# A transformer layer on eight cores: attention walked by query blocks in place of head pairs, with other work interleaved

## The chip, the cores and the metric

The kernel runs on the 8 cores of one Trainium2 chip, one batch element of x on each core, with no exchange between cores. The metric is the device time of the slowest core in microseconds.

## The reference

```python
def attn(X):                       # 16 heads of 64, S = 2048, D = 1024
    q, k, v = split(X @ Wq + bq), split(X @ Wk + bk), split(X @ Wv + bv)
    scores = einsum('bhqd,bhkd->bhqk', q, k) / sqrt(64)
    scores = where(causal, scores, -inf)
    return merge(einsum('bhqk,bhkd->bhqd', softmax(scores), v)) @ Wo + bo
def ffn(x):                        # hidden 3072, int32 weights times 1/127
    return (silu(x @ wg.T) * (x @ wu.T)) @ wd.T
x = x + layernorm(attn(layernorm(x)))
x = x + layernorm(ffn(layernorm(x)))
```

## The kernel before

Each core normalizes and transposes sixteen tiles of 128 rows of x, projects the first half of V and head pair 0 of Q and K, and then walks attention over eight head pairs, each with its four query blocks of 512 columns. A unit of attention is one key tile against one query block: two score matmuls, one exponential on ScalarE, two matmuls with V. The projections of the next pair (and of the second half of V) are spread between the units as fill work; in the last pair the fill is the output projection of the first four row tiles. After a group of units (one pair, one query block), VectorE copies one output bank and ScalarE the other; the denominators go through DRAM to be spread, inverted and broadcast. Then the output projection, the second layer norm and the gate/up units follow, and last the down projection, which runs alone. All five engines follow one list of events, each in its order; PSUM banks 0 to 3 hold scores, 4 and 5 the outputs, 6 and 7 the fill work.

Of the kernel before, what the change touches and what calls it, by code (L numbers as in the profile page):

```python
# [6 lines left out]
F32 = mybir.dt.float32  # L7
# [12 lines left out]
NHC = FF // 128  # L20
EPS = 1e-5
# [6 lines left out]

UNITS = []
GROUP_END = {}  # L30
GROUP_BEGIN = {}
for _c in range(ND):
    for _b in range(NB):
        _kts = list(range(4 * _b, 4 * _b + 4)) + list(range(4 * _b))
        for _kt in _kts:
            _off = max(0, 128 * (_kt - 4 * _b))
            if _kt == _kts[0]:
                GROUP_BEGIN[len(UNITS)] = 4 * _c + _b
            if _kt == _kts[-1]:
                GROUP_END[len(UNITS)] = 4 * _c + _b  # L40
            UNITS.append((_c, _b, _kt, _off, 512 - _off))
NU = len(UNITS)
PER_PAIR = NU // ND


def is_diag(u):
    return UNITS[u][2] >= 4 * UNITS[u][1]


def fill_of(c):  # L50

    pieces = []
    if c < ND - 1:
        for w, si in [("q", 0), ("q", 1), ("q", 2), ("q", 3), ("k", 0), ("k", 1), ("k", 2), ("k", 3)]:
            for i in range(4):
                pieces.append(("qk", w, c + 1, si, i))
            if (w, si) == ("k", 1):
                pieces.append(("nrm", "q", c + 1))
        if c < 4:
            for j in range(4 * c, 4 * c + 4):  # L60
                for i in range(4):
                    pieces.append(("v", 1, j, i))
        end = 0.90 if c < 4 else 0.78
        placed = [(end * (i + 1) / len(pieces), p) for i, p in enumerate(pieces)]
        placed += [(0.84 if c >= 4 else 0.75, ("nrm", "k", c + 1)), (0.89, ("bnd", c + 1)),
                   (0.95, ("bias", c + 1))]
        out, held = [], []
        for t, p in sorted(placed, key=lambda x: x[0]):
            if p[0] in ("qk", "v"):
                out.append((t, p))  # L70
                if p[-1] == 3:
                    out += [(t, h) for h in held]
                    held = []
            elif out and out[-1][1][0] in ("qk", "v") and out[-1][1][-1] != 3:
                held.append(p)
            else:
                out.append((t, p))
        return out
    for j in range(4):
        for h in range(2):  # L80
            for i in range(4):
                pieces.append(("wo", j, h, i))
            if h == 1:
                pieces.append(("lnz", j))
                if j >= 1:
                    pieces.append(("lnx", j - 1))
                if j >= 2:
                    pieces.append(("sq", j - 2))
    return [(0.60 + 0.39 * (i + 1) / len(pieces), p) for i, p in enumerate(pieces)]


def attention_walk():

    due = {}
    for c in range(ND):
        lo = c * PER_PAIR
        cost = [0.2 + 0.00167 * UNITS[u][4] for u in range(lo, lo + PER_PAIR)]
        total = sum(cost)
        todo = fill_of(c)
        done = 0.0  # L100
        for i in range(0, PER_PAIR, 2):
            u = lo + i
            done += cost[i] + cost[i + 1]
            yield ("score", u)
            yield ("score", u + 1)
            if u >= 1 and is_diag(u - 1):
                yield ("mask", u - 1)
            if u >= 4:
                yield ("av", u - 4)
                yield ("av", u - 3)  # L110
                if u - 3 in GROUP_END:
                    g = GROUP_END[u - 3]
                    yield ("fin", g)
                    due.setdefault(u + 6, []).append(("recip", g))
                    due.setdefault(u + 14, []).append(("scale", g))
            if is_diag(u):
                yield ("mask", u)
            for ev in due.pop(u, []):
                yield ev
            while todo and todo[0][0] <= done / total + 1e-9:  # L120
                yield todo.pop(0)[1]
    if is_diag(NU - 1):
        yield ("mask", NU - 1)
    for u in range(NU - 4, NU):
        yield ("av", u)
    yield ("fin", GROUP_END[NU - 1])
    left = [ev for u in sorted(due) for ev in due[u]]
    for ev in left:
        yield ev
# [13 lines left out]
def post_walk():

    n = 0

    def wo(j):
        for h in range(2):
            for i in range(4):
                yield ("wo", j, h, i)  # L150
        yield ("lnz", j)
        yield ("lnx", j - 1)
        yield ("sq", j - 1)

    yield ("sq", 2)
    yield ("yn", 0)
    yield ("yn", 1)
    yield from wo(4)
    yield ("recip", 31)
    yield ("t2", 0)  # L160
    yield ("t2", 1)
    yield ("yn", 2)
    yield ("yn", 3)
    yield from wo(5)
    yield ("t2", 2)
    yield ("t2", 3)
    yield ("yn", 4)
    yield from wo(6)
    yield ("scale", 31)
    for j in range(7, NJ):  # L170
        yield ("t2", j - 3)
        yield ("yn", j - 2)
        yield from wo(j)
        yield ("gu", n)
        n += 1
    yield ("t2", NJ - 3)
    yield ("yn", NJ - 2)
    yield ("lnx", NJ - 1)
    yield ("sq", NJ - 1)
    yield ("gu", n)  # L180
    yield ("t2", NJ - 2)
    yield ("yn", NJ - 1)
    yield ("gu", n + 1)
    yield ("t2", NJ - 1)
    n += 2
    while n < len(GU_ORDER):
        yield ("gu", n)
        n += 1


def full_walk():

    for ev in attention_walk():
        if ev not in (("recip", 31), ("scale", 31)):
            yield ev
    yield from post_walk()


def build_program():
# [46 lines left out]
    s_bv = sbuf("s_bv", 1024, F32, "bv")
    s_bo = sbuf("s_bo", 1024, F32, "bo")
    s_cst = sbuf("s_cst", 640, BF16, "cst")
    s_stg = sbuf("s_stg", 1024, BF16, "stg")
    s_junk = sbuf("s_junk", 1024, BF16, "junk")  # L250
    s_small = sbuf("s_small", 624, F32, "small")

    s_x0 = sbuf("s_x0", 6144, F32, "p")
    s_h = sbuf("s_h", 49152, BF16, "v")
    s_gu = sbuf("s_gu", 8192, BF16, "p")
    s_xa = sbuf("s_xa", 4096, F32, "xt", 16384)
    s_xb = sbuf("s_xb", 8192, F32, "v", 16384)
    s_z = sbuf("s_z", 2048, F32, "q2")
    s_wdt = [sbuf("s_wd%d" % i, 1024, BF16, w, off) for i, (w, off) in enumerate(
        [("oab", 8192), ("oab", 10240), ("r", 0), ("r", 2048)]  # L260
        + [("wv", 2048 * k) for k in range(4)]
        + [("wqk", 8192), ("wqk", 10240), ("bv", 0), ("bv", 2048), ("bo", 0), ("bo", 2048)]
        + [("q2", 2048 * k) for k in range(4)]
        + [("xt", 2048 * k) for k in range(6)])]
# [953 lines left out]
```

## Time and profile before

| | before |
|---|---|
| median of 3 runs (range) | 1058.6 us (1056.9 to 1061.5) |
| profiled execution, time / span of slowest core | 1059.9 us / 1058.3 us |
| TensorE busy | 980.0 us (93%) |
| ScalarE busy | 485.1 us (46%) |
| VectorE busy | 381.2 us (36%) |
| GpSimd busy | 206.2 us (19%) |
| TensorE's share of the chain that ended last | 80% |

The span is the time from the first to the last instruction on the slowest core; an engine's busy time is the union of its instructions. Attention runs from about 92 to 490 us in the trace, the last gate/up units end near 885 us, and the down projection ends the kernel.

### The profile page before, as it was taken

How to read it: one execution, taken by the hardware profiler on the slowest of the kernel's cores; microseconds unless marked ns; L12 is line 12 of the kernel's file. 1: busy time of each engine (PE TensorE's matmuls, PEld its weight loads, DVE VectorE, ACT ScalarE, POOL GpSimd, SP SyncE). 2: the span in 40 equal slices, each digit the busy share in tenths (PEclk: the TensorE clock that was granted, in tenths of full speed). 3: DMA queues.
4: the chain of work that ended last, by engine and by line, in shares of the span. 5: the costliest groups of instructions: out<-in, count | busy, mean ns of one | idle time of the engine just before them, and what ended most of it. 6: DMA issues, size and time to landing. Idle time of an engine off the chain costs nothing.

```text
span 1058.3 us, 16241 instructions; the slowest of 8 cores (1050.7 to 1058.3 us)
## 1 busy us (share of the span) xinstructions
PE 980.0 (93%) x4952; PEld 420.3 (40%) x4952; DVE 381.2 (36%) x713; ACT 485.1 (46%) x586; POOL 206.2 (19%) x401
## 2 busy tenths in 40 slices
PE   2898999999988989788899999999999999999996
PEld 1443333333333333233444444444444444444442
DVE  1634444444453444356566121221221212222222
ACT  2665777777788788976555311111111111010111
POOL 2562111111111112205544200000000000111110
PEclk9999999999999999999899999999999999999999
DMA  8615101010132111511932443333333220223321
GB/s 213 211 20 92 41 22 42 22 42 22 42 62 42 32 31 33 170 32 25 248 127 81 77 93 60 60 60 60 60 60 50 42 38 1 100 88 111 105 95 60
DMA packets 35057, 76.06 MB, mean 72 GB/s; under 512 B 12768, under 2 KB 12896, under 8 KB 34720
## 3 DMA queue, kind: packets, MB, share of 16 engines
q0 software_dynamic: 11728, 35.66, 17.7%
q1 hardware_dynamic: 22816, 39.20, 11.2%
q8 instruction: 45, 0.74, 0.3%
q10 hardware_dynamic: 432, 0.17, 0.1%
q14 instruction: 36, 0.29, 0.1%
HBM read 87.33 MB, written 14.94 MB: 97 GB/s over the span
## 4 chain that ended last, share of the span: by engine, by line
PE 80%; issue 6%; ACT 6%; DVE 3%; DMA 3%; POOL 2%; ACTq 0%; POOLq 0%; DVEq 0%; SPq 0%
PE ps L678 16%; PE ps L654 15%; PE ps L661 15%; PE ps L595 10%; PE ps L476 8%; PE ps L575 6%; PE ps L632 5%; ACT s_p L738 5%; PE ps L464 4%; DMA s_wv<-wv 2%; DVE s_small L800 1%; PE ps L516 1%; DMA s_x<-x 1%; POOL s_small L973 0%; DVE s_v L815 0%
## 5 line engine op out<-in xcount | busy, mean ns | idle before, releaser
L738 ACT ACTIVATE s_p<-ps,s_small 128x1024 bf16<-128x1024 f32 (+1 forms) x320 | 295.9, 985 | 80.6 <-PE ps L575 78.4
L654 PE MATMUL ps<-s_xt,s_gu 128*128 128x512 bf16 x768 | 181.4, 379 | 2.7 <-ACT s_stg L780 2.7
L661 PE MATMUL ps<-s_xt,s_gu 128*128 128x512 bf16 x768 | 181.4, 379 | 0.0
L780 ACT ACTIVATE s_stg<-ps 128x512 bf16<-128x512 f32 x96 | 57.1, 595 | 240.7 <-PE ps L654 240.7
L678 PE MATMUL ps<-s_wd,s_h 128*128 128x512 bf16 x768 | 165.9, 379 | 0.0
L950 DVE TENSOR_TENSOR s_h<-s_stg,ps 128x512 bf16<-128x512 bf16 x96 | 66.1, 688 | 262.0 <-PE ps L661 238.5
L595 PE MATMUL ps<-s_p,s_v 128*128 128x512 bf16 (+3 forms) x640 | 145.1, 349 | 4.3 <-DVE s_oab L900 2.1
L476 PE MATMUL ps<-s_xt,s_wqk 128*128 128x512 bf16 x512 | 128.3, 379 | 0.0
L575 PE MATMUL ps<-s_q,s_k 64*128 64x512 bf16 (+3 forms) x640 | 96.0, 349 | 23.8 <-ACT s_p L738 23.0
L654 PEld LDWEIGHTS ps<-s_xt,s_gu 128*128 128x128 bf16 x768 | 75.0, 98 | 92.9 <-issue 3.2
L678 PEld LDWEIGHTS ps<-s_wd,s_h 128*128 128x128 bf16 x768 | 75.1, 98 | 90.6
L661 PEld LDWEIGHTS ps<-s_xt,s_gu 128*128 128x128 bf16 x768 | 75.1, 98 | 90.6
L788 ACT ACTIVATE s_xs<-s_xs,s_small 128x1024 f32<-128x1024 f32 x16 | 18.4, 1148 | 152.7 <-POOL s_small L977 152.7
L595 PEld LDWEIGHTS ps<-s_p,s_v 128*128 128x128 bf16 x640 | 50.7, 97 | 81.8 <-issue 50.8
L464 PE MATMUL ps<-s_wv,s_xt 128*128 128x512 bf16 x256 | 68.5, 404 | 7.5 <-DVE s_v L815 5.2
L972 POOL TENSOR_SCALAR s_small<-s_small 128x1 f32<-128x1 f32 x48 | 22.9, 478 | 244.9 <-DVE s_small L803 242.3
L476 PEld LDWEIGHTS ps<-s_xt,s_wqk 128*128 128x128 bf16 x512 | 48.6, 98 | 51.7 <-issue 1.1
L990 POOL TENSOR_TENSOR s_q<-s_q 128x512 bf16<-128x512 bf16 x32 | 34.0, 1063 | 176.7 <-DVE s_q L877 176.0
L575 PEld LDWEIGHTS ps<-s_q,s_k 64*128 64x128 bf16 x640 | 25.9, 93 | 98.5 <-issue 97.1
L1002 POOL DMA_DIRECT2D s_gu<-wgu x24 | 13.0, 543 | 223.1 <-PE ps L661 222.5
L867 DVE TENSOR_TENSOR s_p<-s_p,s_cst 128x256 bf16<-128x256 bf16 x128 | 36.7, 301 | 54.7 <-ACT s_p L738 54.4
L990 POOL TENSOR_TENSOR s_q<-s_k 128x512 bf16<-128x512 bf16 x32 | 33.2, 1039 | 93.4 <-DVE s_k L877 92.6
(77 smaller groups left out, 699.5 us busy)
## 6 DMA issues: line engine op xcount, KB each, us to landing
s_gu<-wgu POOLq DMA_DIRECT2D x24, 512.0 KB, 5.1
s_xs<-x SPq DMA_DIRECT2D x16, 512.0 KB, 4.1
s_r<-inv SPq DMA_DIRECT2D x64, 128.0 KB, 2.8
y<-s_xs SPq DMA_DIRECT2D x16, 512.0 KB, 2.9
s_x<-x SPq DMA_DIRECT2D x12, 512.0 KB, 9.6
s_wd<-wd POOLq DMA_DIRECT2D x24, 256.0 KB, 5.9
s_wqk<-wqk POOLq DMA_DIRECT2D x8, 512.0 KB, 5.6
s_xb<-x POOLq DMA_DIRECT2D x8, 512.0 KB, 8.3
```

Of the source, the lines that this page charges most:

```text
L464: m = pe.matmul(bank(b), xt(j // 4, kc, 128 * (j % 4), 128), s_wv[:, 512 * kc:512 * (kc + 1)], start=(kc == 0), stop=(kc == ND - 1))
L476: m = pe.matmul(bank(b), wqk_at(c, w)[:, 128 * kc:128 * (kc + 1)], xt(si, kc, 0, 512), start=(kc == 0), stop=(kc == ND - 1))
L575: m = pe.matmul(bank(2 * (u % 2) + i)[:, 0:w], k_at(c)[64 * i:64 * i + 64, 128 * kt:128 * (kt + 1)], q_at(c)[64 * i:64 * i + 64, 512 * b + ...
L595: m = pe.matmul(bank(4 + i)[:, off:512], v_at(kt, c)[:, 64 * i:64 * i + 128], p_at(u)[:, 512 * i:512 * i + w], start=(u in GROUP_BEGIN), s ...
L632: m = pe.matmul(bank(b), q_at(c)[:, 128 * j:128 * (j + 1)], wo_at(c)[:, 512 * h:512 * (h + 1)], start=(c == 0), stop=(c == ND - 1))
L654: m = pe.matmul(bank(bg), s_gu[:, 2048 * (hc % 4) + 128 * kc: 2048 * (hc % 4) + 128 * (kc + 1)], xt(si, kc, 0, 512), start=(kc == 0), stop ...
L661: m = pe.matmul(bank(bg + 1), s_gu[:, 2048 * (hc % 4) + 1024 + 128 * kc: 2048 * (hc % 4) + 1024 + 128 * (kc + 1)], xt(si, kc, 0, 512), sta ...
L678: m = pe.matmul(bank(b), h_at(hc, 128 * j, 128), s_wdt[hc][:, 512 * h:512 * (h + 1)], start=(hc == 0), stop=(hc == NHC - 1))
L738: act.activation(dst, src, AF.Exp, bias=nB[:, c:c + 1], scale=QSCALE).then_inc(m_ex, 1)
L780: act.activation(s_stg[:, 512 * (k % 2):512 * (k % 2 + 1)], bank(bg), AF.Silu, bias=0.0, scale=1.0 / 127.0).then_inc(m_si, 1)
L950: v.tensor_tensor(h_at(hc, 512 * si, 512), s_stg[:, 512 * (k % 2):512 * (k % 2 + 1)], bank(bg + 1), ALU.mult).then_inc(m_h, 1)
L990: g.tensor_mul(s_q2[:, 2048 * (i % 2) + 512 * si:2048 * (i % 2) + 512 * (si + 1)], src, src).then_inc(m_sq, 1)
```

## The change

The units are ordered by query block first and by head pair inside. Q, K and V are projected block by block: only blocks 0 and 1 of pairs 0 to 3, eight tiles of x, eight tiles of V's first half and four of its second stand ahead of attention; the rest is fill work of query blocks 0 to 2. All of K stays in SBUF, the Q/K weights are loaded three times, and the transposed x is held for two blocks only. The last query block has the output projection of row tiles 0 to 11 with its layer norms and transposes as fill, and twenty gate/up units (ten hidden tiles, first two blocks); their weights are loaded a second time for the other two blocks. V is kept at 130 columns per pair of heads with two columns of ones. VectorE makes both copies of the output banks. The bound under the exponential comes from a power on GpSimd and one matmul per block and four pairs, no longer from Ln and Exp on ScalarE. x1 is read back from DRAM for all sixteen tiles, not for twelve.

The core of the diff (the bodies of the engines follow the new list of events):

```diff
-for _c in range(ND):
-    for _b in range(NB):
+for _b in range(NB):
+    BLOCK_FIRST.append(len(UNITS))
+    for _c in range(ND):
...
+EARLY = 10
+GU_LOADS = list(range(NHC)) + list(range(EARLY))
+GU_ORDER = [(n, hc, si) for n, hc in enumerate(range(EARLY)) for si in range(2)]
...
+def prologue():
+    for j in range(5):
+        if j < 4:
+            yield ("st", j)
+        if j >= 1:
+            yield ("xn", j - 1)
+        if j >= 2:
+            yield ("t1", j - 2)
+    yield from v(0, 0)
...
+    units = []
+    for j in range(16):
+        at = len(units)
+        if j < 12:
+            units += [[("wo", j, h, i) for i in range(4)] for h in range(2)]
+        else:
+            units += [gu(j - 12)]
+        end = len(units)
+        if j < 12:
+            add(end, ("lnz", j))
+        if 1 <= j <= 12:
+            add(end, ("lnx", j - 1))
+        if 2 <= j <= 13:
+            add(end, ("sq", j - 2))
+        if 3 <= j <= 14:
+            add(end, ("yn", j - 3))
+            add(end, ("x2l", j + 1))
+        if 4 <= j <= 15:
+            add(end, ("t2", j - 4))
+    units += [gu(n) for n in range(4, 2 * EARLY)]
...
-            elif ev[0] == "fin":
-                g = ev[1]
-                act.wait_ge(m_av, G_LAST[g] + 1)
...
-                act.copy(oab(g, 1), bank(5)).then_inc(m_ob, 1)
...
                 v.tensor_copy(oab(g, 0), bank(4)).then_inc(m_oa, 1)
+                v.tensor_copy(oab(g, 1), bank(5)).then_inc(m_ob, 1)
...
-                act.activation(dst, src, AF.Exp, bias=nB[:, c:c + 1], scale=QSCALE).then_inc(m_ex, 1)
+                act.activation(dst, src, AF.Exp, bias=nB[:, ND * b + c:ND * b + c + 1],
+                               scale=QSCALE).then_inc(m_ex, 1)
```

## Rows read from the trace of the kernel before

**Rows 1.** Busy time by window: start:end, us, busy by engine, TensorE's clock, DMA, GB/s.

```profile
0.00:132.00 132.00, 103.40 (x573) 45.35 (x573) 55.63 (x127) 75.08 (x82) 47.87 (x107) 1.00 0.46 116
132.00:476.00 344.00, 313.39 (x1703) 117.82 (x1700) 154.00 (x335) 273.82 (x320) 60.28 (x68) 1.00 0.18 46
476.00:582.00 106.00, 97.56 (x514) 45.94 (x513) 66.67 (x101) 60.54 (x75) 53.73 (x116) 0.95 0.43 120
...
1010.00:1058.00 48.00, 38.67 (x180) 17.32 (x177) 12.47 (x17) 5.74 (x5) 5.16 (x17) 0.96 0.21 77
```

**Rows 2.** TensorE's waits over the span: us in total, times, the longest.

```profile
PE ps L575 <- ACT s_p L738: 23.0, 49, 0.8
PE ps L516 <- ACT s_xn L702: 20.0, 5, 13.5
PE ps L516 <- ACT s_xn L764: 6.7, 4, 3.6
```

**Rows 3.** The tile of output copies: ns min/median/max, first and last start.

```profile
L900 DVE COPY s_oab<-ps x32: 684/692/693, 93.0 to 489.4; 128x512 f32<-128x512 f32 x32
```

More of the change, by code:

```diff
@@ L20 @@
 NHC = FF // 128
+NG = NB * ND
 EPS = 1e-5
@@ L92, in attention_walk @@
-def attention_walk():
-    due = {}
[L95 to L123, printed above, removed]
+    return UNITS[u][2] >= 4 * UNITS[u][0]
@@ new lines @@
+EARLY = 10
+GU_LOADS = list(range(NHC)) + list(range(EARLY))
+GU_ORDER = [(n, hc, si) for n, hc in enumerate(range(EARLY)) for si in range(2)]
+GU_ORDER += [(n, n, si) for n in range(EARLY, EARLY + 4) for si in range(3)]
+GU_ORDER += [(n, n, 3) for n in range(EARLY, EARLY + 4)]
+GU_ORDER += [(n, n, si) for n in range(EARLY + 4, NHC) for si in range(NB)]
+GU_ORDER += [(NHC + hc, hc, si) for hc in range(EARLY - 4) for si in (2, 3)]
+GU_ORDER += [(NHC + hc, hc, si) for si in (2, 3) for hc in range(EARLY - 4, EARLY)]
@@ new lines, with qk, v, squares @@
+GU_END = {}
+SI_END = {}
+for _n, (_ld, _hc, _si) in enumerate(GU_ORDER):
+    GU_END[_ld] = _n + 1
+    SI_END[_si] = _n + 1
+FIRST_TWO = max(SI_END[0], SI_END[1])
+def qk(b, c):
+    return [("qk", w, b, c, i) for w in "qk" for i in range(4)]
+def v(half, j):
+    return [("v", half, j, i) for i in range(4)]
+def squares(b, quad):
+    return [("sqr", b, quad, w, i) for i in range(4) for w in "qk"]
+def norms(b, quad):
+    return [("nrm", b, quad, "q"), ("nrm", b, quad, "k"), ("cell", b, quad)]
@@ new lines, in wo, with gu @@
+def wo(j):
+    return [("wo", j, h, i) for h in range(2) for i in range(4)] + [("lnz", j)]
+def gu(n):
+    return [("gu", n, i) for i in range(8)]
+COST = {"qk": 0.44, "v": 0.44, "wo": 0.44, "gu": 0.44, "t1": 0.9, "t2": 0.9, "nrm": 0.3, "bnd": 0.2}
+def prologue():
[7 more added lines that the diff above has]
+    yield from v(0, 0)
+    yield ("t1", 3)
+    yield from v(0, 1)
+    yield from v(0, 2)
+    yield ("st", 4)
+    yield from v(0, 3)
+    yield ("xn", 4)
+    yield ("st", 5)
+    yield from qk(0, 0)[:4]
+    yield ("xn", 5)
+    yield ("st", 6)
+    yield from qk(0, 0)[4:]
+    sq = squares(0, 0)
+    yield from sq[0:2]
+    yield ("t1", 4)
+    yield ("xn", 6)
+    yield ("st", 7)
+    yield ("t1", 5)
+    yield ("xn", 7)
+    yield from qk(0, 1)
+    yield from sq[2:4]
+    yield ("t1", 6)
+    yield ("t1", 7)
+    for j in range(4, 8):
+        yield from v(0, j)
+    yield from qk(1, 0)
+    yield from qk(0, 2)
+    yield from sq[4:6]
+    yield from qk(1, 1)
+    yield from qk(0, 3)
+    yield from sq[6:8]
+    yield from qk(1, 2)
+    yield from norms(0, 0)
+    yield from qk(1, 3)
+    yield ("bnd", 0, 0)
+    for j in range(4):
+        yield from v(1, j)
@@ new lines, in beside, with halves_of, fill_of, add @@
+def beside(units, side):
+    out = []
+    for n, u in enumerate(units):
+        out += side.get(n, []) + u
+    for n in sorted(side):
+        if n >= len(units):
+            out += side[n]
+    return out
+def halves_of(b, c):
+    return [qk(b, c)[:4], qk(b, c)[4:]]
+def fill_of(b, half):
+    side = {}
+    def add(n, *events):
+        side.setdefault(n, []).extend(events)
+    if (b, half) == (0, 0):
+        order = [(0, 4), (1, 4), (0, 5), (1, 5), (0, 6), (0, 7), (1, 6), (1, 7)]
+        units = [u for bc in order for u in halves_of(*bc)]
+        sq = squares(0, 1)
+        for i, n in enumerate((2, 6, 10, 12)):
+            add(n, *sq[2 * i:2 * i + 2])
+        add(0, *[("xl", j) for j in range(8, 12)])
+        for i in range(4):
+            add(8 + 2 * i, ("st", 8 + i))
+        add(12, ("xn", 8))
+        add(14, ("xn", 9))
+        add(14, *norms(0, 1))
+        add(16, ("bnd", 0, 1))
+        return beside(units, side)
+    if b < 3:
+        nxt = (0, 1) if (b, half) == (0, 0) else (b, 1) if half == 0 else (b + 1, 0)
+        if (b, half) == (0, 1):
+            units = [v(1, j) for j in range(4, 8)] + [v(0, j) for j in range(8, 12)]
+            for i in range(4):
+                add(i, ("t1", 8 + i), ("xl", 12 + i))
+            add(0, ("xn", 10))
+            add(1, ("xn", 11))
+            add(4, ("st", 12))
+            add(6, ("st", 13))
+        elif (b, half) == (1, 0):
+            units = halves_of(2, 0) + halves_of(2, 1) + [v(1, 8)] + halves_of(2, 2) + [v(1, 9)] + halves_of(2, 3)
+            add(1, ("xn", 12))
+            add(2, ("xn", 13), ("st", 14))
+            add(4, ("t1", 12), ("st", 15))
+            add(5, ("xn", 14))
+            add(7, ("t1", 13))
+            add(8, ("xn", 15))
+        elif (b, half) == (1, 1):
+            units = halves_of(2, 4) + halves_of(2, 5) + [v(1, 10)] + halves_of(2, 6) + [v(1, 11)] + halves_of(2, 7)
+            add(2, ("t1", 14))
+            add(4, ("t1", 15))
+        else:
+            units = [v(half, 12 + i) for i in range(4)]
+            for i in range(4):
+                units += halves_of(3, 4 * half + i)
+            if half == 0:
+                add(2, ("x2l", 0), ("x2l", 1))
+            else:
+                add(6, ("wol",), ("bol",))
+        n = len(units)
+        for i, e in enumerate(squares(*nxt)):
+            add(i // 2 * (n // 2) // 4, e)
+        add(n * 5 // 8, *norms(*nxt))
+        add(n * 7 // 8, ("bnd",) + nxt)
+        return beside(units, side)
+    units = []
[3 more added lines that the diff above has]
+            units += [[("wo", j, h, i) for i in range(4)] for h in range(2)]
+        else:
+            units += [gu(j - 12)]
[12 more added lines that the diff above has]
+    units += [gu(n) for n in range(4, 2 * EARLY)]
+    add(0, ("x2l", 2), ("x2l", 3))
+    for n in range(4):
+        add(8 + 4 * n, ("gul", n))
+    for i, e in enumerate(squares(3, 1)):
+        add(i // 2, e)
+    add(5, *norms(3, 1))
+    add(7, ("bnd", 3, 1))
+    return beside(units, side)
@@ new lines, in paced, with attention @@
+def paced(events, end):
+    total = sum(COST.get(e[0], 0.0) for e in events)
+    done = 0.0
+    out = []
+    for e in events:
+        done += COST.get(e[0], 0.0)
+        out.append((end * done / total, e))
+    return out
+INV_STEPS = (2, 3, 3, 3)
+SCALE_STEPS = (5, 7, 7, 7)
+def attention():
+    due = {}
+    for b in range(NB):
+        todo = []
+        lo, hi = BLOCK_FIRST[b], BLOCK_FIRST[b + 1]
+        mid = (lo + hi) // 2
+        spans = [(lo, mid, 0), (mid, hi, 1)] if b < 3 else [(lo, hi, 0)]
+        for first, last, half in spans:
+            todo = paced(fill_of(b, half), 0.97)
+            total = sum(0.2 + 0.00126 * UNITS[u][4] for u in range(first, last))
+            done = 0.0
+            for u in range(first, last, 2):
+                done += sum(0.2 + 0.00126 * UNITS[k][4] for k in (u, u + 1))
+                yield ("score", u)
+                yield ("score", u + 1)
+                for k in (u - 2, u - 1):
+                    if k >= 0 and is_diag(k):
+                        yield ("mask", k)
+                if u >= 4:
+                    yield ("av", u - 4)
+                    yield ("av", u - 3)
+                    if u - 3 in GROUP_END:
+                        g = GROUP_END[u - 3]
+                        yield ("fin", g)
+                        due.setdefault(u + 2 * INV_STEPS[g // ND], []).append(("recip", g))
+                        due.setdefault(u + 2 * SCALE_STEPS[g // ND], []).append(("scale", g))
+                yield from due.pop(u, [])
+                while todo and todo[0][0] <= done / total + 1e-9:
+                    yield todo.pop(0)[1]
+            assert not todo
@@ L143, in post_walk @@
[L143 to L188, printed above, removed]
@@ L191, in full_walk, with post, step @@
[L191 to L196, printed above, removed]
+    yield ("fin", NG - 1)
+    for u in sorted(due):
+        yield from due[u]
+def post():
+    n = 2 * EARLY
+    def step(k):
+        return gu(n + k)
+    yield ("post",)
+    yield from step(0)
+    yield ("recip", NG - 1)
+    yield from step(1)
+    yield from step(2)
+    yield ("scale", NG - 1)
+    yield from step(3)
+    for i in range(8):
+        j = 12 + i
+        if j < NJ:
+            yield from wo(j)
+        if 1 <= i <= 4:
+            yield ("lnx", j - 1)
+        if 2 <= i <= 5:
+            yield ("sq", j - 2)
+        if 3 <= i <= 6:
+            yield ("yn", j - 3)
+        if 4 <= i <= 7:
+            yield ("t2", j - 4)
+        yield from step(4 + i)
+    for k in range(n + 12, len(GU_ORDER)):
+        yield from gu(k)
@@ new lines @@
+WALK = list(prologue()) + [("start",)] + list(attention()) + list(post())
+QK_NO = {}
+V_NO = {}
+SQ_NO = {}
+NRM_NO = {}
+DIAG_NO = {}
+BANK = {}
+_sq = 0
+_fill = 0
+_stage = 0
+for _e in WALK:
+    if _e[0] == "qk" and _e[4] == 3:
+        QK_NO[_e[1:4]] = len(QK_NO) + 1
+    if _e[0] == "v" and _e[3] == 3:
+        V_NO[_e[1:3]] = len(V_NO) + 1
+    if _e[0] == "sqr":
+        _sq += 1
+        SQ_NO[_e[1:4]] = _sq
+    if _e[0] == "nrm":
+        NRM_NO[_e[1:4]] = len(NRM_NO) + 1
+    if _e[0] == "mask":
+        DIAG_NO[_e[1]] = len(DIAG_NO) + 1
+    if _e[0] in ("start", "post"):
+        _stage += 1
+        _fill = 0
+    _key = None
+    if _e[0] in ("qk", "v", "wo") and _e[-1] == 0:
+        _key = _e[:-1]
+    elif _e[0] in ("t1", "t2", "nrm", "bnd"):
+        _key = _e
+    elif _e[0] == "gu" and _e[2] in (0, 4):
+        _key = ("gu", _e[1], _e[2] // 4)
+    if _key is not None:
+        if _stage == 0:
+            BANK[_key] = _fill % 8
+        elif _stage == 1:
+            BANK[_key] = 6 + _fill % 2
+        elif _key[0] == "gu":
+            BANK[_key] = _fill % (4 if _key[1] < 2 * EARLY + 12 else 8)
+        elif _key[0] == "wo":
+            BANK[_key] = 4 + _key[2]
+            _fill -= 1
+        else:
+            BANK[_key] = 6 + _key[1] % 2
+            _fill -= 1
+        _fill += 1
@@ L248, in build_program @@
[L248 to L258, printed above, removed]
-    s_wdt = [sbuf("s_wd%d" % i, 1024, BF16, w, off) for i, (w, off) in enumerate(
[L260 to L264, printed above, removed]
+    s_cst = sbuf("s_cst", 516, BF16, "cst")
@@ new lines, in build_program @@
+    s_small = sbuf("s_small", 512, F32, "small")
+    s_x0 = sbuf("s_x0", 4096, F32, "p")
+    s_wo = sbuf("s_wo", 8192, BF16, "wv")
+    s_x2 = sbuf("s_x2", 4096, F32, "xt")
+    s_gu = sbuf("s_gu", 8192, BF16, "wqk")
+    s_z = sbuf("s_z", 2048, F32, "xs")
+    s_yn = sbuf("s_yn", 2048, BF16, "xs", 8192)
+    s_stg = sbuf("s_stg", 1024, BF16, "xs", 12288)
+    s_junk = sbuf("s_junk", 1024, BF16, "xs", 14336)
+    s_bo = sbuf("s_bo", 1024, F32, "bv")
+    s_h = [sbuf("s_h%d" % i, 2048, BF16, w, off) for i, (w, off) in enumerate(
+        [e for c in range(ND) for e in (("k", 4096 * c), ("v", 4160 * c))]
+        + [("p", 4096 * i) for i in range(7)] + [("q2", 0)])]
@@ L266, in build_program @@
+    s_wdt = [sbuf("s_wd%d" % i, 1024, BF16, w, off) for i, (w, off) in enumerate(
+        [("wv", 2048 * i) for i in range(8)] + [("q2", 4096), ("q2", 6144)]
+        + [("xs", 2048 * i) for i in range(4)] + [("bv", 0), ("bv", 2048)]
+        + [("q", 2048 * i) for i in range(8)])]
     IDT = s_cst[:, 0:128]
@@ L538, in pe_prog @@
-        pe.wait_ge(m_cst, 16)
-        for j in range(NJ):
-            head_t(j)
-            if 1 <= j <= 13:
-                head_v(j - 1)
-            if j >= 5 and j % 2 == 1:
-                head_qk("qk"[j // 2 % 2], j // 4 - 1)
-        head_qk("q", 3)
-        head_qk("k", 3)
-        head_v(13)
-        norms("q", 0, fbank())
-        n["f"] += 1
-        head_v(14)
-        norms("k", 0, fbank())
-        n["f"] += 1
-        head_v(15)
-        bound_row(0, fbank())
-        n["f"] += 1
@@ L587, in pe_prog @@
                 if u in GROUP_BEGIN:
-                    pe.wait_ge(m_ve, VE0 if c < 4 else 2 * VE0)
-                    pe.wait_ge(m_vo, NJ)
+                    pe.wait_ge(m_ve, max(V_NO[c // 4, j] for j in range(4 * b, 4 * b + 4)))
+                    if u == 0:
+                        pe.wait_ge(m_vo, 1)
                 for i in range(2):
-                    if u in GROUP_BEGIN and g > 0:
-                        pe.wait_ge((m_oa, m_ob)[i], g)
-                    elif u in GROUP_BEGIN:
-                        claim(4 + i)
-                    m = pe.matmul(bank(4 + i)[:, off:512], v_at(kt, c)[:, 64 * i:64 * i + 128],
-                                  p_at(u)[:, 512 * i:512 * i + w],
+                    if u in GROUP_BEGIN and u > 0:
+                        pe.wait_ge((m_oa, m_ob)[i], GROUP_BEGIN[u])
+                    claim(4 + i)
+                    m = pe.matmul(bank(4 + i)[:, off:512], v_at(kt, c, i), p_at(u)[:, 512 * i:512 * i + w],
                                   start=(u in GROUP_BEGIN), stop=(u in GROUP_END),
@@ new lines, in pe_prog @@
+                bk_ = BANK[ev[:-1]]
+                ld = wqk_load_of(b, c)
+                if i == 0:
+                    claim(bk_)
+                    pe.wait_ge(m_wqk[ld % 3], 16 * (ld // 3 + 1))
+                    pe.wait_ge(m_xc, 4 * b + 4)
+                for kc in (2 * i, 2 * i + 1):
+                    m = pe.matmul(bank(bk_), wqk_at(ld, w)[:, 128 * kc:128 * (kc + 1)], xt(b, kc, 0, 512),
+                                  start=(kc == 0), stop=(kc == ND - 1))
+                if i == 3:
+                    m.then_inc(m_qp, 1)
+                    bank_free[bk_] = (m_qe, QK_NO[w, b, c])
+            elif ev[0] == "v":
+                half, j, i = ev[1:]
+                bk_ = BANK[ev[:-1]]
+                if i == 0:
+                    claim(bk_)
+                    pe.wait_ge(m_wv[half], 16)
+                    pe.wait_ge(m_xc, j + 1)
+                for kc in (2 * i, 2 * i + 1):
+                    m = pe.matmul(bank(bk_), xt(j // 4, kc, 128 * (j % 4), 128),
+                                  s_wv[:, 4096 * half + 512 * kc:4096 * half + 512 * (kc + 1)],
+                                  start=(kc == 0), stop=(kc == ND - 1))
+                if i == 3:
+                    m.then_inc(m_vp, 1)
+                    bank_free[bk_] = (m_ve, V_NO[half, j])
+            elif ev[0] == "t1":
+                j = ev[1]
+                bk_ = BANK[ev]
+                claim(bk_)
+                pe.wait_ge(m_xn, j + 1)
+                transposes(xn_at(j), bk_, m_xt)
+                bank_free[bk_] = (m_xc, j + 1)
+            elif ev[0] == "nrm":
+                b, quad, w = ev[1:]
+                bk_ = BANK[ev]
+                claim(bk_)
+                pe.wait_ge(m_sq, SQ_NO[b, quad, w])
+                for i in range(4):
+                    o = 2048 * (w == "k") + 512 * i
+                    m = pe.matmul(bank(bk_)[32 * i:32 * (i + 1), :], ONES[:, 0:32], s_q2[:, o:o + 512],
+                                  start=True, stop=True, tile_position=(0, 32 * i),
+                                  skip_group_check=True)
+                m.then_inc(m_np, 1)
+                bank_free[bk_] = (m_nx, NRM_NO[ev[1:]])
+            elif ev[0] == "bnd":
+                b, quad = ev[1:]
+                h = 2 * b + quad
+                bk_ = BANK[ev]
+                claim(bk_)
+                pe.wait_ge(m_bc, h + 1)
+                pe.matmul(bank(bk_)[:, 0:4], ONES, bndb[:, 4 * (h % 2):4 * (h % 2) + 4], start=True, stop=True,
+                          skip_group_check=True).then_inc(m_bp, 1)
+                bank_free[bk_] = (m_nb, h + 1)
+            elif ev[0] == "post":
+                for b in range(4):
+                    bank_free[b] = (m_ex, NU)
+                bank_free[4] = (m_oa, NG)
+                bank_free[5] = (m_ob, NG)
@@ L615, in pe_prog @@
             elif ev[0] == "wo":
                 j, h, i = ev[1:]
[L617 to L623 removed]
+                bk_ = BANK[ev[:-1]]
                 if i == 0:
[L625 removed]
+                    claim(bk_)
                     if h == 0 and j % 4 == 0:
[L627 removed]
+                        pe.wait_ge(m_on, 2 * ND * (j // 4 + 1))
@@ L628, in pe_prog @@
                     if j == 0 and h == 0:
-                        for k in range(3):
-                            pe.wait_ge(m_wo[k], 16)
+                        pe.wait_ge(m_wo, 16)
                 for c in (2 * i, 2 * i + 1):
-                    m = pe.matmul(bank(b), q_at(c)[:, 128 * j:128 * (j + 1)],
-                                  wo_at(c)[:, 512 * h:512 * (h + 1)],
+                    m = pe.matmul(bank(bk_), q_at(j // 4, c, 128 * (j % 4), 128),
+                                  s_wo[:, 1024 * c + 512 * h:1024 * c + 512 * (h + 1)],
@@ L668, in pe_prog @@
-        pe.wait_ge(m_wd, 16 * NHC)
+                k, i = ev[1:]
+                ld, hc, si = GU_ORDER[k]
+                w = i // 4
+                bk_ = BANK["gu", k, w]
+                if i == 0:
+                    pe.wait_ge(m_gu[ld % 4], 16 * (ld // 4 + 1))
+                    pe.wait_ge(m_yc, 4 * si + 4)
+                if i % 4 == 0:
+                    claim(bk_)
+                for kc in (2 * (i % 4), 2 * (i % 4) + 1):
+                    m = pe.matmul(bank(bk_), gu_at(ld, w, kc), q_at(si, kc),
+                                  start=(kc == 0), stop=(kc == ND - 1))
@@ L677, in pe_prog @@
                 for hc in range(NHC):
-                    m = pe.matmul(bank(b), h_at(hc, 128 * j, 128),
+                    if j == 0 and h == 0 and hc in (0, 16, 20):
+                        pe.wait_ge(m_wd, 16 * {0: 16, 16: 20, 20: 24}[hc])
+                    m = pe.matmul(bank(b), s_h[hc][:, 128 * j:128 * (j + 1)],
                                   s_wdt[hc][:, 512 * h:512 * (h + 1)],
@@ new lines, in pool_prog @@
+        for ev in WALK:
+            if ev[0] == "st":
+                j = ev[1]
+                g.wait_ge(m_var, j + 1)
+                if j >= 4:
+                    g.wait_ge(m_xn, j - 3)
+                step(g.tensor_copy(mx1[:, j:j + 1], mean_at(j)))
+                rsigma(j, lncell(j, 1), var_at(j), mean_at(j), EPS, lncell(j, 2), m_rs)
+            elif ev[0] == "sqr":
+                b, quad, w, i = ev[1:]
+                c = 4 * quad + i
+                g.wait_ge(m_qe, QK_NO[w, b, c])
+                last = 2 * b + quad - 1
+                if i == 0 and last >= 0:
+                    g.wait_ge(m_np, NRM_NO[last // 2, last % 2, w])
+                src = q_at(b, c) if w == "q" else k_at(c, 512 * b, 512)
+                o = 2048 * (w == "k") + 512 * i
+                g.tensor_mul(s_q2[:, o:o + 512], src, src).then_inc(m_sq, 1)
+            elif ev[0] == "cell":
+                b, quad = ev[1:]
+                h = 2 * b + quad
+                g.wait_ge(m_nx, max(NRM_NO[b, quad, "q"], NRM_NO[b, quad, "k"]))
+                step(g.tensor_tensor(rt[:, 0:1], qn[:, h:h + 1], km[:, h:h + 1], ALU.mult))
+                step(g.tensor_tensor(rt[:, 1:2], rt[:, 0:1], half_, ALU.pow))
+                if h >= 2:
+                    g.wait_ge(m_bp, h - 1)
+                g.tensor_scalar(bndb[:, 4 * (h % 2):4 * (h % 2) + 4], PICK, rt[:, 1:2], None,
+                                ALU.mult).then_inc(m_bc, 1)
+            elif ev[0] == "qk" and ev[1] == "k" and ev[4] == 3 and ev[2] >= 1:
+                b, c = ev[2:4]
+                ld = wqk_load_of(b, c)
+                if ld + 3 < 3 * ND:
+                    g.wait_ge(m_qp, QK_NO["k", b, c])
+                    wqk_load(ld + 3)
+            elif ev[0] == "wol":
+                g.wait_ge(m_vp, 2 * NJ)
+                g.dma_start(s_wo[:].rearrange("p (k n) -> p k n", k=ND),
+                            dWo[:].rearrange("k p n -> p k n")).then_inc(m_wo, 16)
+            elif ev[0] == "x2l":
+                j = ev[1]
+                if j < 2:
+                    g.wait_ge(m_qp, QK_NO["k", 2, ND - 1])
+                    g.wait_ge(m_vp, V_NO[1, 11])
+                elif j < 4:
+                    g.wait_ge(m_qp, 2 * NB * ND)
+                    g.wait_ge(m_vp, 2 * NJ)
+                else:
+                    g.wait_ge(m_yn, j - 3)
+                    g.wait_ge(m_xs[j % 4], 16 * (j // 4))
+                x_again(j)
+            elif ev[0] == "gul":
+                g.wait_ge(m_qp, 2 * NB * ND)
+                g.wait_ge(m_xt, NJ)
+                gu_load(ev[1])
@@ L1146, in sp_prog @@
                 gather(ev[1])
-            elif ev[0] == "lnx" and ev[1] >= 4:
+            elif ev[0] == "xl":
+                sp.wait_ge(m_xn, ev[1] - 3)
+                x_load(ev[1])
+            elif ev[0] == "bol":
+                sp.wait_ge(m_ve, 2 * NJ)
+                sp.dma_start(s_bo[:], dBo).then_inc(m_bo, 16)
+            elif ev[0] == "lnx":
                 x1_store(ev[1])
-        def x1_again(j):
-            sp.wait_ge(m_xs[j - 4], 16)
-            sp.wait_ge(m_yo[j % 4], 16 * (j // 4))
-            sp.dma_start(x_at(j), dX1[128 * j:128 * (j + 1), :]).then_inc(m_xr[j % 4], 16)
+        for j in range(4):
+            x1_again(j)
         for j in range(NJ):
             sp.wait_ge(m_y, j + 1)
-            sp.dma_start(dY[128 * j:128 * (j + 1), :], x_at(j)).then_inc(m_yo[j % 4], 16)
+            sp.dma_start(dY[128 * j:128 * (j + 1), :], x2_at(j)).then_inc(m_yo[j % 4], 16)
             if j >= 1 and j + 3 < NJ:
@@ L1161, in sp_prog @@
             sp.wait_ge(m_yo[i], 64)
-    DIAG_NO = {}
-    for u in range(NU):
-        if is_diag(u):
-            DIAG_NO[u] = len(DIAG_NO) + 1
-    G_LAST = {g: u for u, g in GROUP_END.items()}
     with nc.Block() as blk:
@@ L1208 @@
     consts[:, 384:512] = 1.0
-    consts[:, 512:640] = -0.125
+    for i in range(4):
+        consts[32 * i, 512 + i] = -0.125
     nc = build_program()
```

732 lines of the change are left out of this document (231 added, 501 removed).

## The prediction

> TensorE bounds this kernel: it is busy 980.0 us of the 1058.3 us span, and the change gives it the same matrix products. So the question is its 78 us of idle time and the stretch with the lower clock. By the windows [rows 1] TensorE idles 28.6 us before 132 us, 30.6 us in attention (132 to 476 us), 8.4 us in the passage to the feed-forward part (476 to 582 us) and 9.3 us after 1010 us, with next to nothing between. In the passage the granted clock is 0.95, worth about 5 us.
>
> Start: only eight of the sixteen tiles of x stand ahead of attention. The 13.5 us wait for the first normalized tile [rows 2] stays, later waits shrink: I estimate 22 us idle. Attention: ScalarE is busy 273.8 us of 344, and scores wait 23.0 us for exponentials [rows 1, 2]. The expensive last query block now has output projections and twenty gate/up units beside it, while the short blocks have the projections, so TensorE has more work per exponential everywhere; one bank copy also leaves ScalarE for VectorE, at 0.69 us a copy [rows 3], and VectorE is busy only 154 us there. I estimate 15 us idle. The passage vanishes as a stage: 3 us, and its clock loss goes. The end stays at about 10 us. That is 975 us of work and 50 us idle, 1025 us span, 1027 us as time.
>
> The strongest way to the other side: layer-norm steps of the output projection now sit in ScalarE's queue between exponentials, and transposes already waited up to 3.6 us for them [rows 2]; if each of twelve tiles stalls the exponentials that long, 43 us come back and the time is 1070 us.
>
> I predict 1027 us, range 1008 to 1048, with chances 0.85 faster, 0.06 within 0.5% and 0.09 slower.

## The result and the profile after

The changed kernel takes 1138.3 us (median of 4 runs) against 1057.9 us for the kernel before in the same series: a ratio of 1.0745, with a 95% interval of 1.0706 to 1.0784. It is 80 us slower. In some executions one die shows a lower granted clock and the time is longer (1159.0 us in one of these four); ratios and intervals leave these out, and the medians would be at most 1.7 us lower without them.

| | before | after |
|---|---|---|
| span of the profiled execution, slowest core | 1058.3 us | 1137.8 us |
| TensorE busy / idle in the span | 980.0 / 78 us | 995.8 / 142 us |
| mean granted TensorE clock of that core | 0.993 | 0.966 |
| ScalarE, VectorE busy | 485.1, 381.2 us | 509.1, 427.5 us |
| activation table loads on ScalarE | 2 | 42 |

The 79.5 us of added span are 64 us of idle time and 15.8 us of busy time; the matrix products are the same (4936 matmuls, against 4952 with the few small ones of the old bound), so the added busy time goes with the lower clock. The windows of the changed kernel, which answer to [rows 1], have the columns of that group (start:end, length, then busy time and instructions of TensorE, its weight loads, VectorE, ScalarE and GpSimd, TensorE's granted clock, DMA share, GB/s). Attention runs from about 84 to 660 us:

```profile
0.00:84.00 84.00, 53.49 (x278) 25.52 (x279) 31.81 (x64) 18.60 (x17) 24.66 (x56) 0.96 0.65 146
84.00:420.00 336.00, 286.38 (x1501) 109.68 (x1500) 192.30 (x365) 194.39 (x216) 83.84 (x126) 0.94 0.32 68
420.00:504.00 84.00, 76.55 (x433) 31.55 (x431) 56.17 (x97) 73.03 (x85) 47.80 (x97) 1.00 0.53 155
504.00:660.00 156.00, 130.82 (x644) 51.65 (x643) 29.88 (x58) 144.58 (x145) 9.57 (x20) 0.98 0.28 59
...
700.00:756.00 56.00, 38.32 (x188) 17.51 (x187) 10.44 (x15) 15.69 (x22) 16.50 (x33) 0.85 0.83 169
...
1060.00:1138.00 78.00, 66.19 (x307) 29.80 (x305) 19.00 (x28) 8.05 (x7) 8.73 (x28) 0.96 0.25 88
```

TensorE idles 30.5 us up to 84 us, 49.6 us in the first three query blocks (84 to 420 us, where the clock is 0.94 too), 7.5 us with the output projection as fill, 25.2 us with gate/up units as fill (504 to 660 us, where ScalarE is busy for 144.6 of 156 us), 17.7 us between 700 and 756 us and 11.8 us at the end. TensorE's waits, answering to [rows 2], with total, times and longest (L647 transposes, L662 makes the scores, L680 multiplies with V, L781 is gate/up):

```profile
PE ps L647 <- ACT s_xn L833: 30.5, 6, 13.8
PE ps L662 <- ACT s_p L826: 30.2, 51, 1.8
PE ps L680 <- DVE s_oab L955: 24.1, 10, 5.9
PE ps L781 <- DMA s_gu<-wgu: 15.9, 1, 15.9
PE ps L680 <- DVE s_p L910: 5.7, 1, 5.7
...
PE ps L680 <- DVE s_oab L956: 2.2, 10, 0.2
...
PE ps L647 <- ACT s_yn L857: 1.8, 1, 1.8
```

New are the 24.1 us for the first copied output bank (2.1 us before), one wait of 15.9 us for gate/up weights and one of 5.7 us for a mask; the waits for exponentials (L662) and for the first normalized tiles (L647) have grown. The copies themselves take what they took in [rows 3]:

```profile
L971 DVE TENSOR_TENSOR s_q<-s_oab,s_r x64: 672/689/5672, 139.0 to 673.4; 64x512 bf16<-64x512 f32 x64
L955 DVE COPY s_oab<-ps x32: 677/691/693, 104.0 to 661.8; 128x512 f32<-128x512 f32 x32
L956 DVE COPY s_oab<-ps x32: 673/681/684, 104.7 to 662.4; 128x512 f32<-128x512 f32 x32
```

So a copy is late, not long (minimum, median and maximum in ns stand behind the count). What is long is some of the scalings: up to 5672 ns, where the median is 689.

**Where ScalarE's time goes from 504 us on.** Its timeline in the changed kernel (start, length, operation, count):

```profile
542.61 2.12 ACT L826 ACTIVATE s_p<-ps,s_small 128x1024 bf16<-128x1024 f32 x2 [0.38 <-PE ps L662]
544.75 1.28 ACT L870 ACT_TABLE_LOAD   x1
546.04 0.60 ACT L870 ACTIVATE s_stg<-ps 128x512 bf16<-128x512 f32 x1
546.66 1.28 ACT L826 ACT_TABLE_LOAD   x1
547.95 2.12 ACT L826 ACTIVATE s_p<-ps,s_small 128x1024 bf16<-128x1024 f32 x2
```

Each Silu of a gate unit (0.60 us) stands between two table loads of 1.28 us, since the next exponential needs its own table back. There are 41 such loads in this stretch, 52.6 us. The Trainium skill, in "ScalarE: Activation LUTs", section "What ACT_TABLE_LOAD costs", gives 1283 ns for a load and a drain of about 1380 ns beside it. The trace agrees on the load; a drain isn't seen, as the load starts 0.02 us after the exponential ends.

**What holds VectorE.** Its operations and GpSimd's beside them, and TensorE's wait, in the timeline of the changed kernel:

```profile
341.10 0.53 POOL L1037 DMA_DIRECT2D s_wqk<-wqk  x1 [10.30 <-PE ps L693]
341.64 1.05 POOL L1075 TENSOR_TENSOR s_q<-s_q 128x512 bf16<-128x512 bf16 x1
...
342.33 7.68 DVE L910 TENSOR_TENSOR s_p<-s_p,s_cst 128x256 bf16<-128x256 bf16 x2 [0.91 <-ACT s_p L826]
...
348.63 1.03 POOL L1075 TENSOR_TENSOR s_q<-s_k 128x512 bf16<-128x512 bf16 x1
...
349.94 0.68 DVE L955 COPY s_oab<-ps 128x512 f32<-128x512 f32 x1
...
350.76 1.50 PE L680 MATMUL ps<-s_p,s_v 128*128 128x512 bf16 x3 [5.01 <-DVE s_oab L955]
```

GpSimd squares eight tiles of Q and K in a row, from 341.64 to 349.66 us. Two masks on VectorE, 0.29 us each elsewhere, last as long as the row; the copy follows them, and TensorE waits 5.01 us for it. Such rows stand also before TensorE's waits of 5.74 us (for a mask), 2.44 and 5.88 us (for copies) at 139, 230 and 284 us. So 13.3 of the 24.1 us for the first copy follow rows of squares. Another 7.0 us (5.71 at 194 us and 1.32 at 255 us) follow waits of VectorE for the transfers of the denominators, 6.10 and 5.81 us:

```profile
190.65 1.41 DVE L971 TENSOR_TENSOR s_q<-s_oab,s_r 64x512 bf16<-64x512 f32 x2 [6.10 <-DMA s_r<-inv]
...
193.99 1.82 PE L680 MATMUL ps<-s_p,s_v 128*128 128x512 bf16 x4 [5.71 <-DVE s_oab L955]
```

In the kernel before, the squares come one at a time:

```profile
151.35 1.04 POOL L990 TENSOR_TENSOR s_q<-s_q 128x512 bf16<-128x512 bf16 x1 [3.06 <-DVE s_q L877]
...
154.86 1.04 POOL L990 TENSOR_TENSOR s_q<-s_q 128x512 bf16<-128x512 bf16 x1 [2.47 <-DVE s_q L877]
```

The rows before TensorE's waits named here each start right behind a request for Q/K weights, for which GpSimd had waited on TensorE (10.30 us at 341.10 us, 4.14 to 11.94 us before the others): it finds the squares piled up behind. That this order is the reason was read from the trace; no run changed it.

**What holds the gate/up units at 730 us.** GpSimd's issues and TensorE, from their two timelines of the changed kernel:

```profile
712.85 8.58 POOL L1049 DMA_DIRECT2D s_wd<-wd  x16 [0.43 <-issue]
724.51 0.54 POOL L1046 DMA_DIRECT2D s_gu<-wgu  x1 [3.09 <-PE ps L781]
...
716.90 17.43 PE L781 MATMUL ps<-s_q,s_gu 128*128 128x512 bf16 x80
750.22 6.03 PE L781 MATMUL ps<-s_q,s_gu 128*128 128x512 bf16 x14 [15.89 <-DMA s_gu<-wgu]
```

Sixteen down weights (256 KB each) are requested at once, and the gate/up weights behind them on the same queue land 25 us later, where their median is 5.3 us. The next 14 matmuls take 6.03 us, 0.43 us each, twice what they take later (1410 matmuls in the 304 us from 756 us on), and the granted clock of the window from 700 to 756 us is 0.85: part of it ran at 1.2 GHz in place of 2.4. In the kernel before, the down weights are mostly requested one at a time between gate/up weights, from 597 us on.

### The profile page after: what moved, and what is told of

It is laid out like the page before. It is cut to its first block, busy times and chain, and to the rows that moved or that the text cites. A ratio compares the mean times of both kernels' runs of the same rounds, so it can differ in the third digit from the quotient of the medians.

```text
span 1137.8 us, 16507 instructions; the slowest of 8 cores (1121.7 to 1137.8 us)
## 1 busy us (share of the span) xinstructions
PE 995.8 (88%) x4936; PEld 421.6 (37%) x4936; DVE 427.5 (38%) x753; ACT 509.1 (45%) x570; POOL 221.4 (19%) x433
## 3 DMA queue, kind: packets, MB, share of 16 engines
q1 hardware_dynamic: 23968, 43.40, 11.8%
## 4 chain that ended last, share of the span: by engine, by line
PE 68%; ACT 9%; DMA 8%; issue 7%; DVE 5%; POOL 1%; SPq 0%; DVEq 0%; ACTq 0%; POOLq 0%
PE ps L781 25%; PE ps L802 15%; PE ps L693 8%; PE ps L680 8%; ACT s_p L826 5%; PE ps L662 5%; PE ps L706 4%; PE ps L757 3%; DMA s_gu<-wgu 2%; DMA s_xs<-x 2%; ACT L826 2%; DVE s_q L971 2%; DMA s_wv<-wv 2%; DVE s_small L889 1%; DVE s_p L910 1%
## 5 line engine op out<-in xcount | busy, mean ns | idle before, releaser
L781 PE MATMUL ps<-s_q,s_gu 128*128 128x512 bf16 x1536 | 344.5, 382 | 18.2 <-DMA s_gu<-wgu 15.9
L781 PEld LDWEIGHTS ps<-s_q,s_gu 128*128 128x128 bf16 x1536 | 150.5, 99 | 201.1 <-issue 27.5
L680 PE MATMUL ps<-s_p,s_v 128*128 128x512 bf16 (+3 forms) x640 | 154.9, 361 | 32.8 <-DVE s_oab L955 24.1
L662 PE MATMUL ps<-s_q,s_k 64*128 64x512 bf16 (+3 forms) x640 | 99.2, 359 | 31.4 <-ACT s_p L826 30.2
L680 PEld LDWEIGHTS ps<-s_p,s_v 128*128 128x128 bf16 x640 | 51.4, 99 | 119.6 <-issue 90.0
L877 ACT ACTIVATE s_x<-s_x,s_small 128x1024 f32<-128x1024 f32 x16 | 18.4, 1150 | 152.7 <-POOL s_small L1033 152.7
L1046 POOL DMA_DIRECT2D s_gu<-wgu x34 | 18.0, 529 | 315.4 <-PE ps L781 315.2
L662 PEld LDWEIGHTS ps<-s_q,s_k 64*128 64x128 bf16 x640 | 26.0, 94 | 113.7 <-issue 112.7
L1028 POOL TENSOR_SCALAR s_small<-s_small 128x1 f32<-128x1 f32 x48 | 21.7, 451 | 235.7 <-DVE s_small L892 233.0
L971 DVE TENSOR_TENSOR s_q<-s_oab,s_r 64x512 bf16<-64x512 f32 x64 | 58.0, 906 | 11.9 <-DMA s_r<-inv 10.9
L757 PE MATMUL ps<-s_wo,s_q 128*128 128x512 bf16 x256 | 60.1, 379 | 1.3 <-DVE s_z L981 1.3
L910 DVE TENSOR_TENSOR s_p<-s_p,s_cst 128x256 bf16<-128x256 bf16 x128 | 51.2, 435 | 18.4 <-ACT s_p L826 18.1
L889 DVE BATCH_NORM_STATS2 s_small<-ps 128x6 f32<-128x512 f32 x32 | 22.2, 695 | 70.9 <-PE ps L802 70.9
L1037 POOL DMA_DIRECT2D s_wqk<-wqk x24 | 14.2, 594 | 142.8 <-PE ps L693 142.5
```

Of the source, the lines that this page charges most:

```text
L662: m = pe.matmul(bank(bk_)[:, 0:w], k_at(c, 128 * kt, 128)[64 * i:64 * i + 64, :], q_at(b, c, off, w)[64 * i:64 * i + 64, :], start=True, s ...
L680: m = pe.matmul(bank(4 + i)[:, off:512], v_at(kt, c, i), p_at(u)[:, 512 * i:512 * i + w], start=(u in GROUP_BEGIN), stop=(u in GROUP_END), ...
L757: m = pe.matmul(bank(bk_), q_at(j // 4, c, 128 * (j % 4), 128), s_wo[:, 1024 * c + 512 * h:1024 * c + 512 * (h + 1)], start=(c == 0), stop ...
L781: m = pe.matmul(bank(bk_), gu_at(ld, w, kc), q_at(si, kc), start=(kc == 0), stop=(kc == ND - 1))
L910: v.tensor_tensor(blk, blk, MASK2.rearrange("p (i n) -> p i n", i=2), ALU.mult).then_inc(m_mk, 1)
L971: v.tensor_tensor(q_at(b, c)[r, :], oab(g, i)[r, :], r_at(g)[r, :], ALU.mult).then_inc(m_on, 1)
```

## The experiments

All run against the changed kernel at 1138.3 us; the kernel before took 1057.9 to 1060.2 us beside the first four and 1057.7 to 1062.7 us beside the last two.

**One activation table** (one edit):

```diff
-  act.activation(s_stg[...], bank(BANK["gu", k, 0]), AF.Silu,
+  act.activation(s_stg[...], bank(BANK["gu", k, 0]), AF.Identity if k < 24 else AF.Silu,
```

> The first 24 gate units (the 20 inside attention and 4 behind it) go through Identity in place of Silu, so this part of the function is left out; all else is the changed kernel. Theory A, table loads: in the changed kernel ScalarE loads an activation table 41 times between 504 and 672 us, 1.28 us each, 52.6 us in all, and is busy 144.6 of the 156 us from 504 to 660; without the loads TensorE's 130.8 us bound the stretch, and the kernel takes 1112 to 1120 us against 1138. Theory B, layer-norm steps in ScalarE's queue hold the exponentials back (the prediction's other side): the loads hide behind other waits, and the time stays above 1131 us.

Measured: 1105.8 us, ratio to before 1.0476 (1.0412 to 1.0541), so 32.5 us less; three of its four executions took 1105.2 to 1106.1 us, and one of 1120.3 us widens the interval. The window of this run:

```profile
504.00:660.00 156.00, 154.32 (x784) 62.85 (x785) 46.51 (x87) 95.83 (x112) 13.19 (x29) 1.00 0.29 62
```

TensorE is busy for 154.3 of the 156 us and does 784 matmuls where it did 644, and its wait for exponentials falls from 30.2 to 8.6 us over the whole span. Theory A holds, and the gain is larger than its range: the stretch becomes bound by TensorE, with the clock at 1.00. Layer-norm steps in ScalarE's queue, which stayed where they were, don't hold it.

**Down weights behind the gate/up weights:**

```diff
                 g.wait_ge(m_x1, NJ)
-                for _ in range(16):
-                    wd_load()
...
                     gu_load(ld + 4)
+                if 36 <= k < 52:
+                    wd_load()
```

> Sixteen down-weight loads that stood in one batch ahead of the gate/up load are issued one by one behind later gate/up loads. Theory A, the single wait of 15.9 us on the gate/up weights near 730 us comes from that batch on the same queue: the wait goes, with the half-rate clock behind it, and the time falls by 15 to 20 us, to 1118 to 1123 us. Theory B, the gate/up loads are late because the weights are loaded 34 times in place of 24 and the memory is busy: a wait of 8 us or more stays at the next loads, and the gain is under 8 us.

Measured: 1116.6 us, ratio 1.0543 (1.0525 to 1.0560), 21.7 us less, a little more than theory A's range. No wait for gate/up weights is left among TensorE's larger waits, and the window of this run is nearly full, at the full clock:

```profile
700.00:756.00 56.00, 54.22 (x270) 25.16 (x268) 11.60 (x16) 17.13 (x26) 10.34 (x22) 1.00 0.64 131
```

Theory A holds; the 34 loads in place of 24, which this run keeps, leave no such wait.

**Squares on ScalarE:** the branch for the squares moves from GpSimd's program to ScalarE's.

```diff
-                g.tensor_mul(s_q2[:, o:o + 512], src, src).then_inc(m_sq, 1)
+                act.activation(s_q2[:, o:o + 512], src, AF.Square, bias=0.0, scale=1.0).then_inc(m_sq, 1)
```

> The 64 squares of Q and K for the bound move from GpSimd to ScalarE; nothing else changes. Theory A: bursts of 4 to 8 squares on GpSimd hold single VectorE operations for up to 8.5 us (masks 435 ns in the mean against 301 before, scalings 906 against 745), and the output copies behind them make TensorE wait; without the bursts the masks and scalings go back to about 290 and 700 ns, TensorE's waits for the copies fall from 24 us by 13 or more and its 5.7 us wait for a mask goes, and the time falls by 15 to 30 us. Theory B: VectorE is held by the small transfers of the denominators, which a weight load slows down (waits of 19.6 and 10.9 us): VectorE's long operations go but its waits grow, and the time falls by less than 8 us.

Measured: 1116.7 and 1123.0 us in the two executions that can be compared, so 15 to 22 us less; there is no interval. VectorE's groups in this run (busy us, mean ns, idle before them):

```profile
L981 DVE TENSOR_TENSOR s_q<-s_oab,s_r 64x512 bf16<-64x512 f32 x64 | 43.8, 684 | 19.1 <-DMA s_r<-inv 18.1
...
L920 DVE TENSOR_TENSOR s_p<-s_p,s_cst 128x256 bf16<-128x256 bf16 x128 | 32.3, 285 | 19.1 <-ACT s_p L826 18.8
...
L972 DVE RECIPROCAL s_small<-s_small 128x8 f32<-128x8 f32 x32 | 6.3, 197 | 24.5 <-DMA s_small<-den 24.4
```

Masks take 285 ns (435 in the changed kernel, 301 before it) and scalings 684 (906 and 745). TensorE's wait for the first copy falls from 24.1 to 3.3 us, the wait for a mask is gone, and from 84 to 420 us it does 1629 matmuls in place of 1501. Theory A holds. VectorE's waits for the denominators' transfers grow, as theory B says (from 19.6 and 10.9 us to 24.4 and 18.1), but TensorE's wait for the copies stays at 3.3 us. Its wait for exponentials grows from 30.2 to 35.6 us, and the wait for gate/up weights from 15.9 to 19.3 us. The run moves the squares; it doesn't show what spacing them on GpSimd would do.

**Second copy back on ScalarE:**

```diff
-                v.tensor_copy(oab(g, 1), bank(5)).then_inc(m_ob, 1)
+            elif ev[0] == "fin":   # in ScalarE's program, with the waits it had before
+                act.copy(oab(g, 1), bank(5)).then_inc(m_ob, 1)
```

> The copy of the second output bank goes back from VectorE to ScalarE; nothing else changes. Theory A, the second copy itself matters little (TensorE waits 2.2 us for it in all, 24 us for the first one): the time changes by less than 5 us either way, and TensorE's wait for the first copy stays above 18 us. Theory B, VectorE is overloaded because it makes both copies (21.8 us of extra work): the waits for the first copy fall below 10 us and the time falls by 12 us or more.

Measured: 1136.8 us (1129.8 to 1143.7), ratio 1.0735 (1.0675 to 1.0795), not to be told from the changed kernel, with about 6 us of doubt either way. TensorE still waits 17.4 us for the first copy (in the execution of 1143.7 us), just under the bound set for theory A and far above that for B. Where the second copy is made is not what costs the 80 us.

**The three edits together** (one table, later down weights, squares on ScalarE):

> The three edits together: the first 24 gate units through Identity in place of Silu (that part of the function is left out), the down-weight loads behind the gate/up loads, the squares on ScalarE. Theory A, three separate costs in three stretches, which add up: 1138 less 32, 22 and 22 us, so 1057 to 1067 us, about the time before the change. Theory B, the waits cover one another (an earlier finish only meets the next wait): 1075 us or more.

Measured: 1069.7 us, ratio to before 1.0089 (1.0063 to 1.0116): 68.6 us less, where the single gains add up to 69.5 to 75.8. The time is a little above the range given, and well below theory B's: the costs are separate, with a small overlap at most.

**The same, with an emptier memory queue at the start:**

```diff
         wqk_load(0)
-        wqk_load(1)
-        wqk_load(2)
-        wv_load(1)
...
+                if j == 4:
+                    wqk_load(1)
+                    wqk_load(2)
+                if j == 5:
+                    wv_load(1)
```

> The same three edits, and at the start the Q/K weights of pairs 1 and 2 and the second half of Wv are requested only when tiles 4 and 5 of x have come, so that they don't share the memory queues with x. Theory A, in the changed kernel the fifth tile of x lands only at 41 us because 2.5 MB of weights are moved beside it: TensorE's waits for normalized tiles fall from 30 us to about 20, and the kernel takes 8 to 12 us less than with the three edits alone. Theory B, the start is set by the first tile and by Wv (the 13.7 us wait) and the weights are then late themselves: less than 3 us either way.

Measured: 1068.4 us, ratio 1.0061 (1.0039 to 1.0084), an interval that overlaps the last one. The wait for normalized tiles falls from 31.7 to 26.3 us, and the Q/K weights are then waited for (1.7 us). Theory B in the time: the waits for the first tile (14.4 us) and for the third, which comes while the first half of Wv is on its way (8.05 us), stay. The tile that VectorE takes up at 41.6 us in the changed kernel, and at 36.8 us here, is the sixth and not the fifth.

## Why the prediction was wrong

It forecast 1027 us, from 975 us of TensorE work and 50 us of idle time. The measured time is 1138.3 us. The main cause is three new costs that the interleaving brings: table loads on ScalarE, VectorE held beside GpSimd's squares, and a batch of weight loads ahead of weights needed sooner. Taken away together (the Silu of the first 24 gate units left out, the squares on ScalarE, the batch requested later) they give back 68.6 of the 80 us, at 1069.7 us.

- *"TensorE has more work per exponential everywhere", 15 us idle in attention.* This step failed, and with the most weight: idle time in attention (84 to 660 us) is 82 us, 49.6 us in the first three query blocks (29.5 of them waits for copied banks and a mask, the next step) and 25.2 us in the stretch with gate/up units. For that stretch it counted gate/up units as work for TensorE alone, and table loads at nothing. Each brings a Silu onto ScalarE, and Silu and the exponentials use different activation tables: there are 41 table loads of 1.28 us each, and ScalarE is busy for 144.6 of 156 us. With the Silus of the first 24 gate units replaced by Identity, which brought no load, the kernel took 1105.8 us: 32.5 us, the largest single cost. In the kernel before all Silus came after the last exponential, with one load for the change.
- *VectorE has room (154 us busy in 344), so a bank copy can go there.* The busy share was read rightly but says nothing of what holds the engine. GpSimd's squares now run 4 to 8 in a row, and masks and scalings on VectorE mostly stand still until the row ends (up to 8.5 us); the copies come late, and TensorE waits 24.1 us for the first copied bank, 13.3 us of it right behind such rows, and 5.7 us for a mask. A further 7.0 us follow VectorE's waits for the transfers of the denominators. With the squares on ScalarE the kernel took 1116.7 and 1123.0 us, 15 to 22 us less, and TensorE's wait for the first bank fell to 3.3 us; why the part behind the transfers went too isn't shown. The move of the copy itself doesn't explain the loss: undone, it gave 1136.8 us, with about 6 us of doubt. The Trainium skill, in "SBUF — State Buffer", section "Who interferes with whom", says that a VectorE instruction with two SBUF inputs contends with GpSimd instructions that read SBUF, by an exclusive lock on a port pair that the two engines share. Masks and scalings are of that kind, and the trace agrees on which operations are held; the copies, which read PSUM, keep their 0.69 us.
- *"The passage vanishes as a stage: 3 us".* It moved. Sixteen down-weight loads in one batch stand ahead of gate/up weights on the same queue, TensorE waits 15.9 us, and the next 14 matmuls take 0.43 us each, twice the usual time. With the batch issued one by one behind gate/up weights the kernel took 1116.6 us, 21.7 us less.
- *975 us of work.* The clock was taken as restored; the granted clock is 0.94 from 84 to 420 us, where it was 1.00 before and where the stalls lie, and TensorE's busy time is 995.8 us. With the squares moved to ScalarE the stretch shows 0.97.
- *Start, 22 us idle.* 30.5 us, all of it waiting for normalized tiles, though fewer stand ahead of attention. With the three costs removed and part of the first weights requested later, that wait fell from 31.7 to 26.3 us, but the kernel took 1068.4 us in place of 1069.7, within the intervals.
- *The other side, 1070 us by layer-norm steps in ScalarE's queue.* The side was right and the mechanism wrong. TensorE idles 7.5 us in the stretch with the output projection as fill (420 to 504 us) and waits 1.8 us in all for tiles normalized by these steps; with Identity in place of the Silus, and these steps left where they were, its wait for exponentials is 8.6 us over the whole span.

What separates 1069.7 us (the three costs removed) from the kernel before, about 9 us, was not isolated by a run. In the trace of the run that also spaced the first weights, TensorE is busy for 979.9 us, as in the kernel before, so what is left is idle time: 87 us in place of 78, with 39.0 us in the first three query blocks, where it waits 11.6 us for exponentials and 9.0 us for copied banks. One candidate is the transfers of the denominators, for which VectorE waits 38.0 us in that run (30.5 us in the changed kernel, 11.6 us before): in the changed kernel one of them, requested 0.6 us after a 512 KB weight load, lets VectorE go on only 7.3 us later, where the median to landing is 1.7 us, and each Q/K weight is loaded three times now. That wasn't tried.

## What to carry to other kernels

Before work is moved beside other work to fill an engine, list what each unit of it brings to every other engine, the activation table too: here a 0.60 us Silu cost 3.2 us of ScalarE between exponentials. Read an engine's room from what its operations wait for and share, not from its busy share. And where loads share a queue, the one that is needed first must be requested first; a batch of loads not needed for some 250 us cost 22 us here.

## What was unexpected of the hardware

A mask of 0.29 us on VectorE did not get in between GpSimd's squares, though these are separate instructions of about 1 us: it waited for the whole row, up to 8.5 us for a single mask, and two masks took 7.68 us beside a row of eight squares. It isn't so without exception: among four squares from 279.23 us on, just behind two load requests of GpSimd, masks did get through, two of them in 1.94 us. One square at a time, as in the kernel before, lengthened a mask to 636 ns and a scaling to 1421 ns at most.
